# Order of bulk loads and weight transposes around the last stage of an attention and quantised-gate block on eight cores

### What is the reference?

```python
xn = layernorm(x)                                   # x: 4 x 2048 x 4096 f32
c_q = xn @ w_q_down                                 # 1536 wide
c_kv, k_rope = xn @ w_kv_down, rope(xn @ w_k_rope)  # 512 and 64 wide
q_nope, q_rope = c_q @ w_q_up_nope, rope(c_q @ w_q_up_rope)   # 32 heads
scores = (q_nope @ w_uk) @ c_kv.T + q_rope @ k_rope.T
probs = softmax(causal(scores / sqrt(192)))
s = concat_heads((probs @ c_kv) @ w_uv.T) @ w_out
w = qweight * scales + scaled_zeros                 # int32, 4096 x 4096, groups of 128
g = silu(xn @ w.T + bias)
out = x + s * g
```

### What does the change do?

It acts in two queues. On SyncE, `turn_weights(j)` is moved ahead of `load_integers(j + 2)`, and the separate wait on `w_deq` goes, since `turn_weights` begins with the same wait. On GpSimd, after the first two output weights, every other bulk load now comes behind the last score and the last PT; the order of these loads is new as well, with the second unit of integers (`q_st[1]`) behind all but two of the row loads.

```diff
@@ sync
             for j in range(2, UNITS):
-                sp.wait_ge(w_deq, j + 1)
+                turn_weights(j)
                 if j + 2 < UNITS:
                     load_integers(j + 2)
                 if j % 4 == 3 and j // 4 + 2 < 16:
                     sp.dma_start(out=scz[(j // 4) % 2][:], in_=scz_t[j // 4 + 2]).then_inc(sz_ld[(j // 4) % 2], 16)
-                turn_weights(j)
@@ gpsimd
             load_outputs(0, 0)
             load_outputs(0, 1)
-            gp.wait_ge(qr_ld[0], 16 * 16)
-            gp.wait_ge(qr_ld[1], 16 * 16)
-            load_outputs(2, 0)
-            gp.wait_ge(pj_mm, own_groups_done(31))
+            gp.wait_ge(s_mm, 20 * H)
+            for i in range(8):
+                gp.wait_ge(pt_ld[i], 16 * H)
             load_outputs(1, 0)
             load_outputs(1, 1)
+            gp.wait_ge(xs_st, 16)
+            load_rows(xnT_a, 0, 0, 8)
+            load_outputs(2, 0)
+            load_outputs(2, 1)
+            load_rows(xnT_b, 1, 8, 4)
+            load_rows(xnT_c, 2, 12, 4)
             gp.dma_start(out=q_st[1][:].rearrange("p (c n) -> p c n", c=4),
                          in_=q_t[0, 1].rearrange("c p n -> p c n")).then_inc(q1_ld, 16)
-            gp.wait_ge(xs_st, 16)
-            load_rows(xnT_a, 0, 0, 8)
-            gp.wait_ge(pv_mm, 8 * (H - 1))
-            load_outputs(2, 1)
-            gp.wait_ge(s_mm, 20 * H)
-            load_rows(xnT_b, 1, 8, 4)
-            load_rows(xnT_c, 2, 12, 4)
-            for i in range(8):
-                gp.wait_ge(pt_ld[i], 16 * H)
             load_rows(xnT_d, 3, 16, 8)
             gp.wait_ge(pv_mm, NSLOT)
             load_rows(xnT_e, 4, 24, 8)
```

### What did one profiled run look like?

How to read it: one execution, slowest core, us unless ns; L and a number is a source line. 1 busy time by engine, 2 the same in 40 slices (tenths; PEclk the granted TensorE clock), 3 DMA queues, 4 the chain that set the end, 5 groups by cost and what they waited for, 6 DMA issues and landing times.

```text
span 2207.3 us, 40435 instructions; the slowest of 8 cores (2188.8 to 2207.3 us)
## 1 busy us (share of the span) xinstructions
PE 2099.4 (95%) x14944; PEld 1199.2 (54%) x14944; DVE 1053.2 (48%) x2224; ACT 659.4 (30%) x1035; POOL 89.4 (4%) x144
## 2 busy tenths in 40 slices
PE   4899999999999999999999779999999999999998
PEld 3687444666666666666666434444444444444443
DVE  3785000566666666666666424333333333333333
ACT  2564000555555555555555400000000000000000
POOL 0000000000000000000000110000000000000000
PEclk9899999999999999999999979999999999999999
DMA  9767643698999998989888999899999989999984
GB/s 198 246 225 185 155 77 53 103 135 135 136 135 136 134 139 134 136 135 137 133 127 125 177 232 209 185 185 181 189 168 188 192 188 196 179 190 191 171 171 129
DMA packets 598494, 355.43 MB, mean 161 GB/s; under 512 B 495008, under 2 KB 530208, under 8 KB 592672
## 3 DMA queue, kind: packets, MB, share of 16 engines
q1 hardware_dynamic: 533360, 230.67, 54.9%
q0 software_dynamic: 45984, 87.56, 25.1%
q10 hardware_dynamic: 18960, 34.61, 6.2%
HBM read 284.09 MB, written 25.17 MB: 140 GB/s over the span
## 4 chain that ended last, share of the span: by engine, by line
PE 80%; DMA 14%; DVE 3%; issue 1%; ACT 1%; SPq 0%; POOL 0%; DVEq 0%; ACTq 0%; POOLq 0%
PE ps_all L1172 15%; PE ps_all L1156 12%; DMA wg_r<-w_nat 9%; PE ps_all L657 8%; PE ps_all L711 7%; PE ps_all L773 6%; PE ps_all L787 6%; PE ps_all L774 6%; PE ps_all L731 5%; PE ps_all L720 5%; PE ps_all L743 4%; PE ps_ka L612 2%; PE ps_kb L614 2%; DVE w_nat L1240 2%; DMA PT<-P 2%; DMA xa<-x_ln 1%
## 5 line engine op out<-in xcount | busy, mean ns | idle before, releaser
L1156 PE MATMUL ps_all<-oT,wo_r 128*128 128x512 bf16 x1856 | 410.1, 379 | 0.0
L991 ACT ACTIVATE P<-ps_all,negm 128x2048 bf16<-128x2048 f32 (+7 forms) x256 | 313.2, 1225 | 251.9 <-DVE negm L923 251.9
L923 DVE TENSOR_REDUCE negm<-ps_all 128x1 f32<-128x2048 f32 (+7 forms) x256 | 347.7, 1358 | 81.2 <-PE ps_all L774 64.4
L1156 PEld LDWEIGHTS ps_all<-oT,wo_r 128*128 128x128 bf16 x1856 | 181.6, 98 | 219.0 <-issue 0.2
L1250 DVE TENSOR_TENSOR g_t<-ps_all,g_t 128x512 f32<-128x512 f32 x64 | 44.2, 691 | 524.4 <-ACT g_t L1214 524.4
L1214 ACT ACTIVATE g_t<-ps_all,bias 128x512 f32<-128x512 f32 x64 | 44.0, 688 | 819.3 <-PE ps_all L1172 819.2
L1240 DVE TENSOR_SCALAR w_nat<-q_st,scz 128x128 bf16<-128x128 int32 x1024 | 268.4, 346 | 29.2 <-DMA q_st<-q_t 29.2
L773 PE MATMUL ps_all<-kn,qn 128*128 128x512 bf16 (+1 forms) x640 | 229.8, 359 | 6.9 <-ACT P L991 2.5
L774 PE MATMUL ps_all<-krT,qr 128*128 128x512 bf16 (+1 forms) x640 | 224.7, 359 | 0.0
L920 DVE TENSOR_TENSOR ps_all<-ps_all,mask_sb 128x256 f32<-128x256 f32 x256 | 110.2, 430 | 197.1 <-PE ps_all L774 194.1
L787 PE MATMUL ps_all<-v,PT 128*128 128x128 bf16 x2304 | 171.9, 220 | 20.0 <-DMA PT<-P 20.0
(11 more groups left out here) (76 smaller groups left out, 1910.6 us busy)
## 6 DMA issues: line engine op xcount, KB each, us to landing
q_st<-q_t SPq DMA_DIRECT2D x62, 1024.0 KB, 7.3
xa<-x_ln SPq DMA_DIRECT2D x32, 1024.0 KB, 7.5
wo_r<-wout_t POOLq DMA_DIRECT2D x64, 512.0 KB, 9.8
wh<-wh_t POOLq DMA_DIRECT2D x32, 640.0 KB, 8.7
x_t<-x_res ACTq DMA_DIRECT2D x64, 256.0 KB, 4.9
out_own<-x_t ACTq DMA_DIRECT2D x64, 256.0 KB, 3.5
wqd_bf<-wqd_t POOLq DMA_DIRECT2D x12, 1024.0 KB, 10.2
xn_scr<-xnT_own SPq DMA_DIRECT2D x1, 8192.0 KB, 38.9
```

The lines of the kernel that those rows point to most:

```text
L923: ve.tensor_reduce(negm[h % 2][:, p:p + 1], ps_all[:, 512 * fb:512 * fb + 256 * (i + 1)], axis=AX.X, op=ALU.max, negate=True).then_inc(s_m ...
L991: ac.activation(P[i][:], ps_all[:, 512 * fb:512 * fb + 256 * (i + 1)], AF.Exp, bias=negm[h % 2][:, p:p + 1], accum_out=sums[h % 2][:, p:p ...
L1156: mm = pe.matmul(bank(P_BANKS[u % 6]), wo_r[k][:, (K % 16) * 128:(K % 16) * 128 + 128], oT[:, K * NT + hf * 512:K * NT + hf * 512 + 512], ...
```

### What were the times without the change?

| what | before |
|---|---|
| three timed runs | 2208.69, 2534.05, 2328.51 us |
| the profiled execution, own time | 2208.85 us |
| its span, slowest core | 2207.3 us |
| TensorE busy | 2099.4 us (95%) |
| VectorE / ScalarE busy | 1053.2 / 659.4 us |
| share of the chain of waits: TensorE / DMA | 80% / 14% |
| read / written | 284.09 / 25.17 MB |
| mean granted clock, eight cores | 0.984 to 0.989 |

### Faster or slower?

The edit saved 1.3% of the run time.

| what | before | after |
|---|---|---|
| undisturbed runs | 2208.69, 2222.53 us | 2185.70, 2187.61 us |
| ratio of those, with its 95% interval | | 0.9871 (0.9824 to 0.9918) |
| span of the profiled execution, slowest core | 2207.3 us | 2184.1 us |
| chain of waits: TensorE / DMA | 80% / 14% | 90% / 6% |

The change takes 1.3% off the time: faster, by less than 2%.

What follows compares the result with a forecast made beforehand. The prediction took TensorE to set the pace in the last stage, at 6.91 us for 32 matmuls, stopping only for late gate weights. 2208.7 us less 19, 3 and 6 gave about 2180 us, range 2158 to 2208 us.

Steps and rivals of the forecast that it cites:

- 5 us less already ends every such stop: Last stage: turned gate weights came at most 2.6 us late, so transposes faster by 5 us end all TensorE's stops on them.
- 6 to 12 us expected: Weight transposes in the last stage: time expected for each once it is issued ahead of the integer load.
- The transpose is issued behind the integer load in the same queue and takes 18.35 us: Last stage: a weight transpose behind a 1 MB integer load took 18.35 us; the last, with none ahead, 5.54 us.
- Worth 19.2 us and 3.4 us of clock: Last stage: ending TensorE's 12 stops on gate weights saves 19.2 us, and about 3.4 us more from slow-clocked matmuls after stops.
- 5 to 8 us net at the turn: Turn from attention to last stage: holding back bulk loads speeds the turned probabilities; 5 to 8 us remain after owed loads.
- 44 us would have needed 22 us from the turn, and not 20: Whole kernel: over 2% faster needs 44 us, thus 20 us from the turn; chance 0.16.
- The way to the other side: At the turn, delayed loads stop TensorE for 35 us or more while weight transposes stay slow: about 2215 us, no gain.

### Why the prediction came near the time and where three of its steps failed

The prediction gave 2180 us and a small gain, from three terms: 19 us of TensorE's stops on late gate weights, 3 us of clock, 6 us at the turn from attention to the last stage. The kernel took 2185.7 and 2187.6 us against 2208.7 and 2222.5 us before, ratio 0.9871 (0.9824 to 0.9918). Below, "turn" runs from the last rotary projection (near 1194 us) to the fourth gate unit, "last stage" from there to the 63rd of 64 units, and "stops" are TensorE's waits for turned gate weights from 1420 to 2140 us. A block of gate weights is turned in two halves, one transpose each. Where no core is named, numbers are means over eight cores in one execution.

**The main cause is the swap of transpose and integer load.** With the swap alone the kernel took 2187.6 to 2188.0 us, ratio 0.9897 (0.9852 to 0.9942), and with the held-back loads alone 2210.0 to 2224.5 us, ratio 1.0033 (1.0003 to 1.0064). TensorE has about 24 us of other work between the end of a gate unit and the second half that needs the new weight. Of these, 7.5 us went before the transpose was issued (SiLU, product, sum, 4.2 us of dequantisation, one or two load issues), which leaves 16.6 us. The transposes of the second halves took 15.8 us on average, and TensorE stopped for them 87 times on the eight cores; after, they took 11.2 us, and it stopped once. The stops fell from 14.1 to 0.05 us, the last stage from 817.0 to 801.2 us.

**"5 us less already ends every such stop": right for the steady part.** The transposes of the second halves fell from 15.8 to 11.2 us, the others from 8.7 to 5.7 us, and in those 720 us one stop of 0.4 us was left on one of eight cores. Median over both halves on the slowest core 11.6 to 6.6 us, inside the 6 to 12 us expected. The stop at the last block, where TensorE has no projection left to do meanwhile, did not end: it grew from 2.2 to 4.4 us on the slowest core, and the last transpose took 8.0 us in place of 6.1 us. Why it took longer is open.

**"The transpose is issued behind the integer load in the same queue and takes 18.35 us": the step that failed in its reason.** With the loads issued by ScalarE's queue at the same moment, nothing stood ahead of the transposes, and they were nearly as slow as before: median 11.6 us on the slowest core of both, 8.9 and 14.8 us by halves. What makes them slow is what moves when they do. The Trainium skill, page "DMA: Bandwidth & Descriptors", section "Issuing engines are not separate DMA queues", says that transfers started by different engines run on the same 16 DMA engines and interleave; these 11.6 us agree. The swap cures it because the load, behind the transpose in one queue, starts after it: in the two units near 1740 us of the profile after it was issued 2.0 and 3.9 us behind.

The 30th and 31st of 32 blocks separate the two kinds of traffic. No output weights are left to load there, and the transposes of second halves took 8.2 us with the megabyte ahead, 8.4 us with it in ScalarE's queue at the same moment, 4.4 us with it behind, and 4.5 us with it issued 5.5 to 6.8 us ahead (16 transposes in each kernel). So it is the moment of the load that counts and not its queue, and it is worth some 4 us. The prediction gave the output weights no part in the 18.35 us, and they have the larger one: a whole block of them, two loads of 512 KB in bf16, moves beside each of the earlier second halves (in the main one issued some 3 us ahead of the transpose and one within 1 us of it), and these took 15.8 us before and 11.2 us after, so some 7 us more.

**The run with the loads in ScalarE's queue shows something the prediction lacked.** Its stops fell from 14.1 to 3.1 us and its time to 0.9923 (0.9898 to 0.9948) with transposes of the second halves only 1.0 us faster. They were also issued 0.7 us earlier after the gate unit (6.8 in place of 7.5 us, since no load issue stands ahead). Worked out from the traces transpose by transpose, 13.2 us of lateness before becomes 6.4 us by the earlier issue alone, 6.6 us by the faster landing alone, and 2.7 us by both. Near a limit, 1 us on each side counts for many stops. That is arithmetic on the traces and takes the two as independent, which they need not be: with only the small load of scales moved behind the transpose and the megabyte still ahead, the transposes of every other block were issued 0.5 us earlier and took 16.2 in place of 15.1 us, and the kernel gained nothing, 1.0027 (0.9995 to 1.0059).

**"Worth 19.2 us and 3.4 us of clock": the stops were sized too large, the clock was right.** 19.2 us was the slowest core of before. Over eight cores and with the last block, TensorE's waits for gate weights in the last stage fell from 17.2 to 4.8 us, by 12.4 us: the steady part gave 14.1 us, and the last block took 1.8 us back. The other 3.4 us of the 15.8 us are TensorE's busy time for the same matmuls (798.9 to 795.5 us). The clock shows in the kernel before: sixteen matmuls after a stop of 2.6 us took 5.30 us at a mean granted clock of 0.68, and after one of 1.6 us 3.63 us at 1.00 (stretch, its length, busy time and instructions of TensorE, its weight loads and three other engines, clock, DMA share, GB/s):

```profile
1498.47:1503.77 5.30, 5.30 (x17) 2.09 (x18) 0.00 (x0) 0.00 (x0) 0.00 (x0) 0.68 0.96 238
1673.56:1677.19 3.63, 3.63 (x17) 1.66 (x18) 0.00 (x0) 0.00 (x0) 0.00 (x0) 1.00 1.27 266
```

**"5 to 8 us net at the turn" from the held-back loads: wrong; it is about nothing.** Held back alone, they left the turn at 176.9 us (176.1 before); on top of the swap, at 173.4 us (172.8 with the swap alone). The mechanism was forecast well and the balance was not. On the slowest core the wait on the turned probabilities PT fell from 20.0 to 0.6 us, the wait for the second block's output weights came out at 8.5 us (8 forecast), and the second unit of integers landed 35.4 us after its issue, behind 8 MB, and made gate weights late by 7.6 us, and by 16.4 us where the transposes are slow as well. With the swap in both kernels, 18.8 us of waiting for PT were traded for 8.3 us on output weights and 8.4 us on gate weights. The wait on turned outputs (9.0 us before) stayed at 9.5 us. With that one load of integers moved ahead of the rows, the turn took 168.7 us, so holding back the rest is worth some 4 us once this load is not held back with it; the times of the whole kernel (2181.2 to 2187.0 us) don't separate that from scatter.

**That the sum came near is in part luck.** The three terms make 28 us; what answers them is 12.4, 3.4 and 2.7 us, together 18.5 us, and the 2.7 us come from the swap. The ratio 0.9871 rests on two executions of the kernel before, one of them 2222.5 us; against the mean of eleven later ones, 2210.4 us, it would be 0.989. Small beside that: with 22 us from the first two terms, 44 us would have needed 22 us from the turn, and not 20.

**The way to the other side** (delayed loads stop TensorE for 35 us at the turn while transposes stay slow) did not come: the two new waits were 8.5 and 7.6 us.

### What carries over to other kernels?

Where a short transfer with a deadline and a long one without one are released by the same event, issue the short one first and let the long one stand behind it; another queue for the long one doesn't keep it out of the way. Compare each wait with its slack, not with its length: stops end as soon as the slowest transfers fit. A microsecond gained ahead of them counts too, if the transfer does not take longer for it. Loads that are held back are still owed: find the one among them with the earliest use, and keep that one in front.

### What did the runs show of the hardware that was not expected?

A DMA transpose of 128 x 2048 bf16 took 8.7 us from issue to landing with 1 MB of loads beside it, in its own queue ahead of it or in another (8.9 us), 15.8 us with two loads of output weights (512 KB each in bf16, read as f32) beside it as well, 11.2 us with those but the megabyte issued behind it (3.6 us in the median), and 4.2 to 4.4 us with the megabyte behind it and no output weights.
